# Turning the first tile with TensorE instead of a transposing DMA, in a gated graph network kernel on one core

## The chip, the cores and the metric

One NeuronCore of a Trainium2 chip runs the whole kernel. The metric is the device time in microseconds (us) of one execution, lower is better. Engines are called by their profile names: PE is TensorE (PEld its weight loads), DVE is VectorE, ACT is ScalarE, POOL is GpSimd, SP is SyncE, which issues most of the DMAs.

## The reference

128 graphs of 128 nodes with 128 features go through a layer normalization with a relu, then three layers of message passing, each with one gated recurrent cell (the same weights in all layers); the result is added to the input. Cut to what matters:

```python
h = jnp.maximum(_layernorm(x, axis=-1), 0.0)
h0 = h
A = (adj != 0)
for i in range(3):
    m = jnp.einsum('bnd,de->bne', h, weight[i])
    aggr = jnp.einsum('bst,bsd->btd', A, m)
    gi, gh = aggr @ w_ih.T + b_ih, h @ w_hh.T + b_hh      # r, z, n parts
    r, z = sigmoid(i_r + h_r), sigmoid(i_z + h_z)
    n = tanh(i_n + r * h_n)
    h = (1 - z) * n + z * h
return x + h
```

## The kernel before

**Tiles and steps.** Four graphs lie side by side in a tile of 128 partitions by 512 columns; four tiles (j = 0 to 3) are a batch, and there are eight batches. A step t is one layer of one tile: steps 0 to 3 are layer 0 of tiles 0 to 3, steps 4 to 7 layer 1, steps 8 to 11 layer 2. Values that go into a matmul are split into two float16 parts, `hi` and `lo` (part 0 and 1), and each product of the cell is three matmuls of 512 columns (hi by hi, hi by lo, lo by hi; lines L316 to L318 of the helper `product`). The layer's weight is folded into w_ih ahead of time (`fold`, three times, once for each layer), so a step is: `aggregate` (eight matmuls of 128 columns, L332), and six products, three with the recurrent weights `whh` and the state `hT`, three with the folded weights `wgi` and the aggregate `aggT`.

**Layouts.** The state is needed in two orders. The normalized first state is made in `nat` (nodes on partitions), which `aggregate` reads as it is. The recurrent products read `hT` (features on partitions). In the kernel before, all four tiles of the first batch go from `nat` to `hT` by a transposing DMA of SP (`turn_into_hT`, L252). POOL then adds both parts to a float32 copy, `h32` (`first_h32`).

**Queues.** Each engine works through a hand-written list in order, with semaphore waits between engines. For the steady part the order is given by slot functions and tables of due steps. The head (the first batch up to step 3 or so) has lists of its own, and they are what the change touches. The lists of before, in order, from about 6 us on:

- PE: twelve matmuls on zeros (`keep_warm(WARM)`), `fold(0)`, four more on zeros, `fold(1)`, `fold(2)`, four more on zeros, `aggregate` of step 0, `hidden_r(0, 0)` (the three matmuls of whh for gate r), then step 0. A step in the head (`slot` with `late=True`) is: wait for `agg_lo`, product r with wgi, (in step 0: product n with whh, and a wait for `copy_folded(1)`), product z with whh, `aggregate` of the next step, product z with wgi, wait for `reset` of DVE, product n with wgi, then for the next step product r with whh and product n with whh.
- ACT: `head_relu`, `head_first_tile` (the hi part of tile 0), `whh_hi`, four `head_norm(1, q)`, `head_first_hi(1)`, `agg_hi(0, 0)`, `wgi_hi(0)`, `copy_folded(1)`, `copy_folded(2)`, `head_norm(2, 0)`, `r_sigmoid(0, 0)`, three `head_norm(2, q)`, `agg_hi(0, 1)`, `z_sigmoid(0, 0)`, `head_first_hi(2)`, `tanh(0, 0)`, `head_norm(3, 0)`, `head_norm(3, 1)`, `r_sigmoid(0, 1)`, two `head_norm(3, q)`, `head_first_hi(3)`, `agg_hi(0, 2)`, `z_sigmoid(0, 1)`, `tanh(0, 1)`, `state_hi(0, 0)`. `head_norm(j, 0)` waits for `shifted(0, j)` of DVE.
- DVE: the lo parts of tile 0, `shifted(0, 1)`, `split_lo(0)` (lo part of whh), `head_cast(0)` (the adjacency of tile 0 to float16), two tiny bias operations, `head_stats(2)`, `head_moments(2)`, `head_first_lo(1)`, `agg_lo(0, 0)`, `split_wgi(0)`, `shifted(0, 2)`, `head_stats(3)`, `head_moments(3)`, `head_cast(1)`, `reset(0, 0)`, `shifted(0, 3)`, `head_cast(3)`, `agg_lo(0, 1)`, `head_first_lo(2)`, `new_state(0, 0)` (two operations, the second gives h), `reset(0, 1)`, `head_first_lo(3)`, `agg_lo(0, 2)`, and on. `shifted(0, j)` needs the `rstd` that POOL makes from `head_moments(j)`.
- POOL: `inverse_std` of tiles 0, 1, 2 (each a small addition and a power), `head_cast(2)`, `inverse_std` of tile 3, `first_h32(0, 0)`, `times_state(0, 0)` (z times the state, the input p of `new_state`), `first_h32(0, 1)`, `times_state(0, 1)`, `state_lo(0, 0)`, and on. The change adds nothing to this list past its first two microseconds and moves nothing in it.
- SP: the loads of the first batch, then for each tile j a wait for its lo part, `turn_into_hT(j)`, and for j = 0 and 1 a load of the next batch's x.

PE's `hidden_n` of step 1 waits for the adjacency of tile 3 (`head_cast(3)`), since that cast compares with a PSUM bank of zeros that the product overwrites.

Of the kernel before, what the change touches and what calls it, by code (L numbers as in the profile page):

```python
# [5 lines left out]
P = 128  # L6
QUAD = 4
TILE = QUAD * P
TILES = 4
# [8 lines left out]
WARM, WARM_FOLDED = 12, 4  # L18
# [66 lines left out]
def gnn_program(nc, x, x_t, adj, packed, out):  # L85
# [10 lines left out]
    with ExitStack() as ctx:  # L96
        def sbuf(name, shape, dtype=f32):
            return ctx.enter_context(nc.sbuf_tensor(name, [P, *shape], dtype))
# [4 lines left out]
        def sem(name):  # L103
            return ctx.enter_context(nc.semaphore(name))
# [20 lines left out]
        minus_half = sbuf("minus_half", [QUAD])  # L125
        eps = sbuf("eps", [QUAD])
        warm = sbuf("warm", [1])

        w_raw = sbuf("w_raw", [PACKED])
        whh = sbuf("whh", [2, GATES * P], f16)  # L130
# [44 lines left out]
        warm_made, relu_made, head_zero, head_shift, head_normed, head_hi, head_lo = (  # L175
            sem("warm_made"), sem("relu_made"), sem("head_zero"), sem("head_shift"), sem("head_normed"),
            sem("head_hi"), sem("head_lo"))
        head_mean, head_hidden, fold_copied = sem("head_mean"), sem("head_hidden"), sem("fold_copied")


# [53 lines left out]
        def _(sp):  # L234
            def load_x(b, j):
                sp.dma_start(x_nat[:, j, :], x_dram[b, j]).then_inc(x_loaded[j], 16)
# [55 lines left out]
            load_x(0, 3)  # L292
            load_adj(0, 2)
            load_adj(0, 3)
            for j in range(TILES):
                sp.wait_ge(head_lo, parts_to(j))
                turn_into_hT(j)
                if j < 2:
                    load_x(1, j)
            for t in range(FIRST):  # L300
                slot(HEAD, 0, t)
            with sp.Fori(0, batches - 3) as b:
# [9 lines left out]
        def _(pe):  # L312
# [7 lines left out]
            def aggregate(kind, b, t):  # L320
                l, j = layer_tile(t)
                if l == 0:
                    pe.wait_ge(adj_ready[j], b + (t // STEPS + 1))
                    if kind == HEAD and t < STEPS:
                        pe.wait_ge(head_lo, parts_to(j))
                    else:
                        pe.wait_ge(first_lo_ready, made_to(b + t // STEPS, j))
                else:
                    pe.wait_ge(nat_ready[j], nat_to(b, t))
                for q in range(QUAD):  # L330
                    for part in range(2):
                        last = nc.tensor.matmul(agg_ps[:, q * P:(q + 1) * P],  # L332
                                                nat[:, l, j, part, q * P:(q + 1) * P],
                                                adj16[:, j, q, :], start=(part == 0), stop=(part == 1))
                last.then_inc(agg_made, 1)
# [53 lines left out]
            def fold(l):  # L389
# [2 lines left out]
                nc.tensor.matmul(folded(l), w_raw[:, at:at + P],  # L392
                                 w_raw[:, WIH_AT:WIH_AT + GATES * P], start=True, stop=True).then_inc(w_folded, 1)

            def keep_warm(n):

                for _ in range(n):
                    nc.tensor.matmul(r_ps[:, :], aggT[:, 1, 1, 0:P], aggT[:, 1, 1, :], start=True, stop=True)
# [3 lines left out]
            pe.wait_ge(wih_loaded, 16)  # L402
            fold(0)
            keep_warm(WARM_FOLDED)
            pe.wait_ge(next_loaded, 16)
            fold(1)
            fold(2)
            keep_warm(WARM_FOLDED)
            aggregate(HEAD, 0, 0)
            pe.wait_ge(wlo_ready, 1)  # L410
            hidden_r(0, 0)
            pe.wait_ge(wlo_ready, 2)
# [17 lines left out]
        def _(act):  # L430
# [29 lines left out]
            def head_first_tile():  # L460
                act.wait_ge(relu_made, QUAD)
                act.wait_ge(rstd_ready, 1)
                for q in range(QUAD):
                    cols = slice(q * P, (q + 1) * P)
                    nc.scalar.activation(nat[:, 0, 0, 0, cols], x_nat[:, 0, cols], ACT.Copy,
                                         scale=rstd[:, 0, q:q + 1]).then_inc(head_hi, 1)

            def head_norm(j, q):
                if q == 0:
# [9 lines left out]
            def agg_hi(b, t):  # L479
                act.wait_ge(agg_made, steps_to(b, t))  # L480
                nc.scalar.activation(aggT[:, t % 2, 0, :], agg_ps[:, :], ACT.Copy).then_inc(agg_hi_ready, 1)  # L481
# [58 lines left out]
            def wgi_hi(l):  # L540
                if l:
                    act.wait_ge(fold_copied, l)
                else:
                    act.wait_ge(w_folded, 1)
                nc.scalar.activation(wgi[:, l, 0, :], w_fold[:, l - 1, :] if l else folded(0), ACT.Copy,
                                     scale=WSCALE).then_inc(whi_ready, 1)
# [11 lines left out]
            head_relu()  # L558
            head_first_tile()
            whh_hi()  # L560
            for q in range(QUAD):
                head_norm(1, q)
            head_first_hi(1)
            agg_hi(0, 0)
            wgi_hi(0)
            copy_folded(1)
            copy_folded(2)
            act.wait_ge(fold_copied, 2)
            head_norm(2, 0)
            act.wait_ge(bias_ready, 2)  # L570
            r_sigmoid(0, 0)
            for q in range(1, QUAD):
                head_norm(2, q)
            agg_hi(0, 1)
            z_sigmoid(0, 0)
            head_first_hi(2)
            tanh(0, 0)
            head_norm(3, 0)
# [27 lines left out]
        def _(dve):  # L606
# [142 lines left out]
            def head_first_tile_lo(q):  # L749
# [2 lines left out]
                nc.vector.scalar_tensor_tensor(nat[:, 0, 0, 1, cols], x_nat[:, 0, cols], rstd[:, 0, q:q + 1],  # L752
                                               nat[:, 0, 0, 0, cols], ALU.mult, ALU.subtract).then_inc(head_lo, 1)

            def head_first_lo(j):
                dve.wait_ge(head_hi, parts_to(j))
                nc.vector.tensor_tensor(nat[:, 0, j, 1, :], normed_ps[:, j % 2, :], nat[:, 0, j, 0, :],
                                        ALU.subtract).then_inc(head_lo, 1)
# [6 lines left out]
            def split_wgi(l):  # L765
                split_lo(l + 1, wgi[:, l], w_fold[:, l - 1, :] if l else folded(0))
# [8 lines left out]
            for q in range(QUAD):  # L775
                head_first_tile_lo(q)
            shifted(0, 1).then_inc(head_shift, 1)
            split_lo(0, whh, w_raw[:, WHH_AT:WHH_AT + GATES * P])
            head_cast(0)
            nc.vector.tensor_tensor(bias_rz[:, :], w_raw[:, BIAS_AT:BIAS_AT + 2],  # L780
                                    w_raw[:, BIAS_AT + GATES:BIAS_AT + GATES + 2], ALU.add).then_inc(bias_ready, 1)
            nc.vector.tensor_scalar(bias_hn[:, :], w_raw[:, BIAS_AT + GATES + 2:BIAS_AT + GATES + 3], WSCALE, None,
                                    ALU.mult).then_inc(bias_ready, 1)
            head_stats(2)
            head_moments(2)
            head_first_lo(1)
            agg_lo(0, 0)
            split_wgi(0)
            shifted(0, 2).then_inc(head_shift, 1)
            head_stats(3)  # L790
            head_moments(3)
            head_cast(1)
            dve.wait_ge(bias_ready, 2)
            dve.wait_ge(head_hidden, 1)
            reset(0, 0)
            shifted(0, 3).then_inc(head_shift, 1)
            head_cast(3)
            agg_lo(0, 1)
            head_first_lo(2)
            new_state(HEAD, 0, 0)  # L800
            reset(0, 1)
            head_first_lo(3)
            agg_lo(0, 2)
# [17 lines left out]
        def _(pool):  # L821
# [71 lines left out]

            nc.gpsimd.memset(minus_half[:, :], -0.5).then_inc(const_made, 1)
            nc.gpsimd.memset(eps[:, :], EPS).then_inc(const_made, 1)
            pool.wait_ge(const_made, 2)
            inverse_std(0, 0)
            inverse_std(0, 1)
# [48 lines left out]
```

## Time and profile before

| what | value |
|---|---|
| median of 3 runs | 439.43 us (438.54 to 439.96) |
| the profiled execution | 439.43 us, its span on the core 437.6 us |
| PE busy | 428.1 us, 98% of the span |
| DVE busy | 344.5 us, 79% |
| ACT busy | 344.1 us, 79% |
| POOL busy | 334.7 us, 76% |

The span runs from the first to the last instruction; 1.83 us of the device time lie outside it. Busy shares are means over the whole span, so they say nothing of the head by themselves. A matmul of 512 columns is shown with about 0.38 us, of which the last 0.16 us overlap the next one: back to back they start every 0.216 us. Where a row shows xN, its duration is from the first start to the last end.

### The profile page before, as it was taken

To read this page: it belongs to the slowest core of one execution; us is meant where nothing else is said; L and a number is where in the kernel's file an instruction comes from. 1 tells how busy PE (TensorE), PEld (TensorE's weight loads), DVE (VectorE), ACT (ScalarE), POOL (GpSimd) and SP (SyncE) were. 2 spreads that over 40 slices of the span, in tenths; PEclk is the share of its full clock that TensorE was granted. 3 is DMA by queue.
4 is the path that set the end of the run, shared out by engine and by line. 5 is a ranking of instruction groups with operands and counts; after the bars stand their busy time and mean duration, and the time that the engine had idled before them with its cause. 6 is when DMAs were issued, how large, how long until landed. Compare 5 with 4: busy or idle time off the path is not lost.

```text
span 437.6 us, 8225 instructions
## 1 busy us (share of the span) xinstructions
PE 428.1 (98%) x2528; PEld 214.2 (49%) x2528; DVE 344.5 (79%) x738; ACT 344.1 (79%) x621; POOL 334.7 (76%) x309
## 2 busy tenths in 40 slices
PE   8999999999999999999999999999999999999995
PEld 3445444454545555555555454545554545454542
DVE  6888896887978788787887878788797878776665
ACT  6877986888778887788878887788877888776764
POOL 2686699868797887887788787986879778786554
PEclk9999999999999999999999999999999999999999
DMA  8578543694428844387525864268542874345331
GB/s 258 109 170 205 108 115 93 165 221 112 117 73 193 215 98 120 82 213 185 115 76 134 220 149 104 89 167 215 120 120 72 190 208 81 99 96 109 85 74 72
DMA packets 120693, 59.59 MB, mean 136 GB/s; under 512 B 103520, under 2 KB 104544, under 8 KB 120672
## 3 DMA queue, kind: packets, MB, share of 16 engines
q1 hardware_dynamic: 119952, 58.48, 54.7%
q10 hardware_dynamic: 720, 0.86, 0.6%
q8 instruction: 10, 0.16, 0.2%
q14 instruction: 11, 0.09, 0.1%
HBM read 25.76 MB, written 8.39 MB: 78 GB/s over the span
## 4 chain that ended last, share of the span: by engine, by line
PE 87%; DVE 4%; POOL 3%; ACT 2%; DMA 2%; issue 1%; SPq 0%; DVEq 0%; POOLq 0%
PE agg_ps L332 9%; PE n_ps L316 9%; PE r_ps L316 9%; PE r_ps L318 9%; PE r_ps L317 9%; PE z_ps L318 8%; PE z_ps L317 8%; PE z_ps L316 8%; PE n_ps L318 8%; PE n_ps L317 8%; DMA w_raw<-in_packed 1%; POOL p_buf L869 1%; DMA hT<-nat 1%; DVE aggT L653 1%; DVE n_ps L703 1%
## 5 line engine op out<-in xcount | busy, mean ns | idle before, releaser
L869 POOL TENSOR_TENSOR p_buf<-z_buf,h 128x512 f32<-128x512 f32 x96 | 121.3, 1263 | 10.2 <-ACT z_buf L490 9.2
L850 POOL TENSOR_TENSOR hT<-h,hT 128x512 f16<-128x512 f32 x64 | 74.1, 1158 | 62.5 <-ACT hT L501 62.5
L691 DVE SCALAR_TENSOR_TENSOR n_ps<-z_buf,n_ps 128x512 f32<-128x512 f32 x95 | 66.0, 695 | 49.8 <-ACT n_ps L495 49.1
L495 ACT ACTIVATE n_ps<-n_ps,w_raw 128x512 f32<-128x512 f32 x95 | 62.9, 662 | 34.2 <-PE n_ps L318 34.2
L485 ACT ACTIVATE r_buf<-r_ps,bias_rz 128x512 f32<-128x512 f32 x96 | 66.0, 687 | 22.8 <-PE r_ps L318 19.5
L698 DVE TENSOR_TENSOR h<-p_buf,n_ps 128x512 f32<-128x512 f32 x94 | 64.6, 687 | 18.0 <-POOL p_buf L869 15.9
L653 DVE TENSOR_TENSOR aggT<-agg_ps,aggT 128x512 f16<-128x512 f32 x96 | 65.9, 686 | 15.2 <-ACT aggT L481 13.6
L703 DVE SCALAR_TENSOR_TENSOR n_ps<-n_ps,bias_hn,r_buf 128x512 f32<-128x512 f32 x95 | 71.6, 753 | 0.8 <-ACT r_buf L485 0.8
L490 ACT ACTIVATE z_buf<-z_ps,bias_rz 128x512 f32<-128x512 f32 x95 | 65.0, 684 | 1.5
L481 ACT ACTIVATE aggT<-agg_ps 128x512 f16<-128x512 f32 x96 | 56.3, 586 | 8.3 <-PE agg_ps L332 7.6
L332 PEld LDWEIGHTS agg_ps<-adj,nat 128*128 128x128 f16 x768 | 50.9, 98 | 22.7 <-DVE adj L640 0.2
L433 ACT ACTIVATE normed_ps<-x_nat,shift,rstd 128x128 f32<-128x128 f32 x124 | 56.0, 457 | 3.2 <-DVE shift L625 2.2
L332 PE MATMUL agg_ps<-adj,nat 128*128 128x128 f16 x768 | 58.5, 219 | 0.0
L501 ACT ACTIVATE hT<-h 128x512 f16<-128x512 f32 x64 | 40.2, 628 | 15.3 <-DVE h L698 15.3
L858 POOL TENSOR_TENSOR x_out<-h,x_out 128x512 f32<-128x512 f32 x30 | 38.2, 1273 | 15.2 <-DVE h L698 15.2
L316 PE MATMUL n_ps<-aggT,wgi 128*128 128x512 f16 x96 | 36.4, 379 | 1.5 <-DVE n_ps L703 1.5
L316 PE MATMUL r_ps<-hT,whh 128*128 128x512 f16 x96 | 36.4, 379 | 1.2 <-DMA hT<-nat 1.2
L830 POOL TENSOR_TENSOR h<-hT 128x512 f32<-128x512 f16 x32 | 37.3, 1167 | 0.0
L316 PE MATMUL r_ps<-aggT,wgi 128*128 128x512 f16 x96 | 36.4, 379 | 0.5 <-DVE wgi L762 0.3
L317 PE MATMUL r_ps<-aggT,wgi 128*128 128x512 f16 x96 | 36.4, 379 | 0.0
L318 PE MATMUL r_ps<-aggT,wgi 128*128 128x512 f16 x96 | 36.4, 379 | 0.0
L316 PE MATMUL z_ps<-hT,whh 128*128 128x512 f16 x96 | 36.4, 379 | 0.0
(103 smaller groups left out, 821.8 us busy)
## 6 DMA issues: line engine op xcount, KB each, us to landing
adj_raw<-in_adj SPq DMA_DIRECT2D x32, 256.0 KB, 3.1
x_out<-in_x_t SPq DMA_DIRECT2D x32, 256.0 KB, 2.9
out<-x_out SPq DMA_DIRECT2D x31, 256.0 KB, 2.2
x_nat<-in_x SPq DMA_DIRECT2D x29, 256.0 KB, 2.9
nat<-hT SPq DMA_TRANSPOSE x64, 3.1
hT<-nat SPq DMA_TRANSPOSE x32, 3.2
x_nat<-in_x ACTq DMA_DIRECT2D x2, 128.0 KB, 2.9
x_nat<-in_x SPq DMA_DIRECT2D x2, 128.0 KB, 2.6
```

The lines of the kernel that those rows point to most:

```text
L316: nc.tensor.matmul(ps, w[:, 0, cols], h[:, 0, :], start=first, stop=False, skip_group_check=onto)
L317: nc.tensor.matmul(ps, w[:, 0, cols], h[:, 1, :], start=False, stop=False, skip_group_check=onto)
L318: return nc.tensor.matmul(ps, w[:, 1, cols], h[:, 0, :], start=False, stop=last, skip_group_check=onto)
L332: last = nc.tensor.matmul(agg_ps[:, q * P:(q + 1) * P], nat[:, l, j, part, q * P:(q + 1) * P], adj16[:, j, q, :], start=(part == 0), stop= ...
L485: nc.scalar.activation(r_buf[:, t % 2, :], r_ps[:, :], ACT.Sigmoid, bias=bias_rz[:, 0:1], scale=1 / WSCALE).then_inc(r_ready, 1)
L490: nc.scalar.activation(z_buf[:, t % 2, :], z_ps[:, :], ACT.Sigmoid, bias=bias_rz[:, 1:2], scale=1 / WSCALE).then_inc(z_ready, 1)
L653: nc.vector.tensor_tensor(aggT[:, t % 2, 1, :], agg_ps[:, :], aggT[:, t % 2, 0, :], ALU.subtract).then_inc(agg_lo_ready, 1)
L691: nc.vector.scalar_tensor_tensor(n_ps[:, p, :], z_buf[:, p, :], 1.0, n_ps[:, p, :], ALU.subtract, ALU.mult).then_inc(q_ready, 1)
L698: nc.vector.tensor_tensor(target, p_buf[:, p, :], n_ps[:, p, :], ALU.subtract).then_inc(h_ready, 1)
L703: nc.vector.scalar_tensor_tensor(n_ps[:, t % 2, :], n_ps[:, t % 2, :], bias_hn[:, :], r_buf[:, t % 2, :], ALU.add, ALU.mult).then_inc(rgh_ ...
L850: nc.gpsimd.tensor_tensor(hT[:, l + 1, j, 1, :], h32[:, l + 1, j, :], hT[:, l + 1, j, 0, :], ALU.subtract).then_inc(lo_ready, 1)
L869: made = nc.gpsimd.tensor_tensor(p_buf[:, p, cols], z_buf[:, p, cols], h32[:, l, j, cols], ALU.mult)
```

## The change

The first tile of the first batch is no longer turned by DMA. PE multiplies each of its eight 128 by 128 blocks (four graphs, two parts) with an identity matrix, the hi part into the PSUM bank `r_ps`, the lo part into a half of `n_ps`; ACT copies the one and DVE the other to `hT`, each with 8 of the 16 counts that the readers wait for. POOL makes the identity at the start. `aggregate` of step 0 goes ahead of `fold(1)` and `fold(2)`, the second group of four matmuls on zeros goes away, and the lists of ACT, DVE and SP in the head are put in a new order.

```diff
+        ident = sbuf("ident", [P], f16)
@@ SP
-            for j in range(TILES):
+            for j in range(1, TILES):
                 sp.wait_ge(head_lo, parts_to(j))
                 turn_into_hT(j)
-                if j < 2:
-                    load_x(1, j)
+                if j < 3:
+                    load_x(1, j - 1)
@@ PE
+            def turn_first_tile():
+                for part, bank, made in ((0, r_ps[:, :], head_hi), (1, n_ps[:, 0, :], head_lo)):
+                    pe.wait_ge(made, QUAD)
+                    for q in range(QUAD):
+                        cols = slice(q * P, (q + 1) * P)
+                        last = nc.tensor.matmul(bank[:, cols], nat[:, 0, 0, part, cols], ident[:, :], start=True, stop=True)
+                    last.then_inc(head_turned, 1)
...
             fold(0)
             keep_warm(WARM_FOLDED)
+            pe.wait_ge(ident_made, 2)
+            turn_first_tile()
+            aggregate(HEAD, 0, 0)
             pe.wait_ge(next_loaded, 16)
             fold(1)
             fold(2)
-            keep_warm(WARM_FOLDED)
-            aggregate(HEAD, 0, 0)
@@ ACT
+            def head_turned_hi():
+                act.wait_ge(head_turned, 1)
+                nc.scalar.activation(hT[:, 0, 0, 0, :], r_ps[:, :], ACT.Copy).then_inc(first_T_ready[0], 8)
...
             whh_hi()
-            for q in range(QUAD):
+            wgi_hi(0)
+            head_turned_hi()
+            head_norm(1, 0)
+            agg_hi(0, 0)
+            for q in range(1, QUAD):
                 head_norm(1, q)
             head_first_hi(1)
-            agg_hi(0, 0)
-            wgi_hi(0)
             copy_folded(1)
             copy_folded(2)
-            act.wait_ge(fold_copied, 2)
-            head_norm(2, 0)
             act.wait_ge(bias_ready, 2)
             r_sigmoid(0, 0)
-            for q in range(1, QUAD):
-                head_norm(2, q)
             agg_hi(0, 1)
             z_sigmoid(0, 0)
+            act.wait_ge(fold_copied, 2)
+            for q in range(QUAD):
+                head_norm(2, q)
             head_first_hi(2)
             tanh(0, 0)
             head_norm(3, 0)
@@ DVE
+            def head_turned_lo():
+                dve.wait_ge(head_turned, 2)
+                nc.vector.tensor_copy(hT[:, 0, 0, 1, :], n_ps[:, 0, :]).then_inc(first_T_ready[0], 8)
...
             shifted(0, 1).then_inc(head_shift, 1)
+            head_cast(0)
+            head_turned_lo()
             split_lo(0, whh, w_raw[:, WHH_AT:WHH_AT + GATES * P])
-            head_cast(0)
...
+            agg_lo(0, 0)
+            split_wgi(0)
+            head_first_lo(1)
             head_stats(2)
             head_moments(2)
-            head_first_lo(1)
-            agg_lo(0, 0)
-            split_wgi(0)
-            shifted(0, 2).then_inc(head_shift, 1)
-            head_stats(3)
-            head_moments(3)
             head_cast(1)
             dve.wait_ge(bias_ready, 2)
             dve.wait_ge(head_hidden, 1)
             reset(0, 0)
-            shifted(0, 3).then_inc(head_shift, 1)
+            shifted(0, 2).then_inc(head_shift, 1)
+            head_stats(3)
+            head_moments(3)
             head_cast(3)
             agg_lo(0, 1)
             head_first_lo(2)
             new_state(HEAD, 0, 0)
+            shifted(0, 3).then_inc(head_shift, 1)
             reset(0, 1)
@@ POOL
+            nc.gpsimd.memset(ident[:, :], 0.0).then_inc(ident_made, 1)
+            pool.wait_ge(ident_made, 1)
+            nc.gpsimd.affine_select(out=ident[:, :], in_=ident[:, :], compare_op=ALU.not_equal, fill=1.0,
+                                    base=0, pattern=[[-1, P]], channel_multiplier=1).then_inc(ident_made, 1)
```

## Rows read from the trace of the kernel before

**Rows 1.** Busy time of each engine by stretch of the span, granted clock, DMA share

```profile
12.00:25.00 13.00, 11.91 (x66) 5.31 (x67) 11.23 (x24) 11.39 (x24) 8.88 (x9) 1.00 0.46 91
25.00:40.00 15.00, 15.00 (x95) 7.66 (x94) 12.98 (x35) 11.82 (x22) 11.72 (x12) 1.00 0.81 191
40.00:60.00 20.00, 19.39 (x113) 9.16 (x111) 16.96 (x39) 16.84 (x34) 14.66 (x17) 1.00 0.55 126
60.00:80.00 20.00, 18.87 (x118) 9.35 (x116) 15.29 (x35) 15.14 (x28) 18.22 (x15) 1.00 0.41 103
150.00:200.00 50.00, 50.00 (x298) 25.19 (x297) 40.24 (x87) 40.67 (x74) 40.57 (x36) 1.00 0.57 139
```

**Rows 2.** PE in order of time in the head: start us, us, operation [idle before]

```profile
1.19 5.30 PE L398 MATMUL r_ps<-aggT 128*128 128x512 f16 x12 [1.19 <-DVE aggT L768]
7.70 1.03 PE L398 MATMUL r_ps<-aggT 128*128 128x512 f16 x4
8.77 0.91 PE L392 MATMUL z_ps<-w_raw 128*128 128x384 f32 x2
11.03 0.61 PE L332 MATMUL agg_ps<-adj,nat 128*128 128x128 f16 x8
13.52 0.39 PE L316 MATMUL r_ps<-aggT,wgi 128*128 128x512 f16 x1 [0.27 <-DVE wgi L762]
21.12 0.39 PE L316 MATMUL n_ps<-aggT,wgi 128*128 128x512 f16 x1
26.02 0.39 PE L316 MATMUL n_ps<-aggT,wgi 128*128 128x512 f16 x1
27.96 0.38 PE L316 MATMUL r_ps<-aggT,wgi 128*128 128x512 f16 x1
```

**Rows 3.** ACT in order of time in the head

```profile
7.92 1.61 ACT L433 ACTIVATE normed_ps<-x_nat,shift,rstd 128x128 f32<-128x128 f32 x4
9.56 0.60 ACT L477 ACTIVATE nat<-normed_ps 128x512 f16<-128x512 f32 x1
12.54 0.50 ACT L550 ACTIVATE w_fold<-z_ps 128x384 f32<-128x384 f32 x1
14.44 0.69 ACT L485 ACTIVATE r_buf<-r_ps,bias_rz 128x512 f32<-128x512 f32 x1 [0.35 <-PE r_ps L318]
17.83 0.66 ACT L495 ACTIVATE n_ps<-n_ps,w_raw 128x512 f32<-128x512 f32 x1
```

**Rows 4.** DVE in order of time in the head

```profile
8.46 0.69 DVE L640 TENSOR_TENSOR adj<-adj_raw,n_ps 128x512 f16<-128x512 int32 x1
9.20 0.86 DVE L738 BATCH_NORM_STATS2 stats<-x_nat 128x6 f32<-128x128 f32 x4
10.10 0.38 DVE L619 BATCH_NORM_AGGREGATE mean_var<-stats 128x2 f32<-128x6 f32 x4
12.31 0.69 DVE L653 TENSOR_TENSOR aggT<-agg_ps,aggT 128x512 f16<-128x512 f32 x1 [1.25 <-ACT aggT L481]
12.91 0.55 DVE L762 SCALAR_TENSOR_TENSOR wgi<-fold_ps,wgi 128x384 f16<-128x384 f32 x1
15.27 0.76 DVE L703 SCALAR_TENSOR_TENSOR n_ps<-n_ps,bias_hn,r_buf 128x512 f32<-128x512 f32 x1
16.16 1.11 DVE L625 SCALAR_TENSOR_TENSOR shift<-mean_var,rstd 128x4 f32<-128x4 f32 x1
```

**Rows 5.** POOL in order of time in the head

```profile
10.84 1.01 POOL L826 TENSOR_TENSOR rstd<-var_eps,minus_half 128x4 f32<-128x4 f32 x1
11.82 1.94 POOL L844 TENSOR_SCALAR adj<-adj_raw 128x512 f16<-128x512 int32 x1
16.10 1.16 POOL L830 TENSOR_TENSOR h<-hT 128x512 f32<-128x512 f16 x1
17.53 1.27 POOL L869 TENSOR_TENSOR p_buf<-z_buf,h 128x512 f32<-128x512 f32 x1 [0.27 <-ACT z_buf L490]
```

**Rows 6.** DMA issues of the stretch 11 to 12 us: us from issue to landing

```profile
hT<-nat SPq DMA_TRANSPOSE x1, 3.2
```

More of the change, by code:

```diff
@@ L177, in gnn_program @@
             sem("head_hi"), sem("head_lo"))
+        ident_made, head_turned = sem("ident_made"), sem("head_turned")
         head_mean, head_hidden, fold_copied = sem("head_mean"), sem("head_hidden"), sem("fold_copied")
```

## The prediction

> **What bounds the kernel now.** I read first the busy time by stretches. From 80 us to the tail PE has no idle time (the row of 150 to 200 us stands for them); of 40 to 80 us it idles 1.7 us, of 25 to 40 us nothing, of 12 to 25 us 1.1 us [rows 1]. So past the head PE sets the pace, everything there is paced by PE's own products, and a change of the head moves the end by as much as it moves PE's first uninterrupted product. That product in the trace is r of step 3 at 27.96 us [rows 2]. The question is therefore only: when do PE's products of steps 1, 2 and 3 start after the change? For that I read the four engines in order of time from 7 to 28 us and take a duration for every kind of instruction from them [rows 2 to 5], then walk through the new lists. Hand-overs cost 0.03 us from ACT to DVE or back (1.61 us after 7.92 is 9.53, the next begins at 9.56 [rows 3]) and 0.06 us to PE. On ACT and DVE an instruction begins about 0.08 us ahead of the end shown for the one in front (12.91 against 12.31 + 0.69 [rows 4]). Four matmuls on zeros take 1.03 us, so they start every 0.216 us and a product of three takes 0.65 us; eight matmuls of 128 columns take 0.61 us, 0.46 us of PE's time and 0.16 us until the last lands [rows 2]. I use these throughout; times are on the trace's axis.
>
> **The turning itself.** PE's four matmuls on zeros end at 7.70 + 4 x 0.216 = 8.57; both parts of tile 0 are there by then. The trace holds no multiplication by an identity; the eight matmuls of `aggregate` have the same shape and type, and I price the turning like them: 8.57 to 9.03, its hi half landed at 8.96, its lo half at 9.19. The identity costs a memset and a select on POOL at about 1 us. No such select is in the trace. Below, it costs nothing, since POOL has nothing to do until 4.7 us; above, even at the 1.94 us of POOL's longest instruction [rows 5] it is done by 3 us. Nothing, then; without this cover it would delay tile 0's rstd by its own length. `head_cast(0)` ran at 8.46 without waiting [rows 4], so its data are there by then; it moves ahead of `split_lo`, ends between 9.02 and 9.15, and `aggregate` of step 0 runs 9.08 to 9.54 (11.03 before). ACT's copy of the turned hi part (0.59, like the other copies of 512 columns [rows 3]) ends at 9.56, DVE's (0.6 to 0.69 by its nearest row, `agg_lo`) at 9.8 to 9.9; both are ahead of their first reader.
>
> **Step 0 starts earlier.** The two folds take 0.7 us each (8.77 and its successor [rows 2]) and end at 10.9. `hidden_r` of step 0 follows, to 11.55. ACT: `head_norm(1, 0)` to 9.95, `agg_hi(0)` 9.88 to 10.46. DVE: `split_lo` and biases to 10.5, `agg_lo(0)` 10.49 to 11.18, `split_wgi(0)` to 11.65. Product r of step 0 starts at 11.71, against 13.52: 1.8 us gained, by the turning, the aggregate's place and the dropped zeros together.
>
> **What was moved behind it.** That gain is paid for in DVE's and ACT's lists. ACT does three `head_norm(1, q)` to 11.60 (three quarters of 1.61), `head_first_hi(1)` 11.63 to 12.23, two copies of folds (0.50 each) to 13.07, `r_sigmoid(0)` 12.99 to 13.68. DVE does `head_first_lo(1)` 12.26 to 12.92 and only then the statistics of tile 2, 12.84 to 13.71, and its moments to 14.13 (0.86 and 0.38 [rows 4]): they ended at 10.48 before, so they are 3.65 us later. `head_cast(1)` 14.05 to 14.72, `reset(0)` 14.64 to 15.40. PE waits for this cast: `aggregate` of step 1 at 14.78 to 15.24, z with wgi to 15.89, n with wgi to 16.53. Tile 1's transposing DMA is issued at 12.95 and lands 3.2 us later [rows 6], at 16.15, so `hidden_r` of step 1 runs 16.53 to 17.18 without a wait. DVE: `shifted(2)` at 15.48 (tile 2's rstd is POOL's of 14.16 + 0.28 + 1.01 = 15.45), statistics and moments of tile 3 to 16.84, `head_cast(3)` to 17.43; with it PE's `hidden_n` of step 1 runs 17.49 to 18.14, and product r of step 1 starts at 18.14. SP's loads for the next batch move from 9.2 and 12.4 us to about 14 and 21 us and are first read past 25 us: nothing.
>
> **POOL, which nobody moved, is now late.** It makes rstd of tile 2 by 15.45, then `head_cast(2)` (1.94) to 17.37, rstd of tile 3 (0.28 + 1.01) to 18.60, `first_h32(0)` (1.16) to 19.70, `times_state(0)` (1.27 [rows 5]) to 20.94. So h of step 0 is made at 20.97 to 21.66. ACT's side is ready sooner: `agg_hi(1)` to 16.02, `z_sigmoid(0)` to 16.77, four `head_norm(2, q)` to 18.30, `head_first_hi(2)` to 18.93, `tanh(0)` (0.66 [rows 3]) to 19.50, and the first half of `new_state` to 20.24. Between 20.24 and 20.97 DVE waits for POOL.
>
> **The new wait.** `shifted(0, 3)` now stands behind `new_state(0, 0)` in DVE's list, while ACT's `head_norm(3, 0)` and `(3, 1)`, which need it, still stand ahead of `r_sigmoid(0, 1)`. Everything of step 1 that follows hangs on it: ACT's queue behind that wait is r_sigmoid(1), agg_hi(2), z_sigmoid(1), tanh(1); DVE's reset(1) waits for the first; PE's product n of step 1 for reset(1). `shifted(3)` is issued at 21.58. In the trace the same tiny instruction took 1.11 us when it was issued at 16.16 just behind POOL's `first_h32(0)` (16.10 to 17.26 [rows 4, 5]), although it is worth 0.15 us elsewhere. POOL runs `first_h32(1)` from 20.9 to 22.05, so I end the shift at 22.1 instead of 21.73. The Trainium skill, "GPSIMD Engine Reference", section "Key points", says that POOL shares its SBUF interfaces with DVE and contends with instructions of two SBUF inputs; `shifted` has two, and the row at 16.16 agrees; without the rule's hold the sum would be 0.37 us smaller. Two norms take 0.85, to 22.97; `r_sigmoid(1)` (0.69) 22.89 to 23.58; `reset(1)` (0.76) 23.62 to 24.38. PE's product n of step 1 starts at 24.44, against 21.12: 3.3 us late. PE has finished z with wgi at 20.8 and idles 3.6 us there.
>
> **What comes back.** n, hidden r and hidden n run to 26.38. ACT behind r_sigmoid(1): two norms to 24.37, `head_first_hi(3)` to 25.0, `agg_hi(2)` to 25.5; DVE's `agg_lo(2)` to 26.31; product r of step 2 at 26.38. z with whh, aggregate, z with wgi end at 28.77; `z_sigmoid(1)` and `tanh(1)` end at 26.70, POOL's p of step 1 at 27.41, h at 28.14, reset(2) at 28.82; product n of step 2 at 28.88, against 26.02. From there PE has no wait: 0.65 for each of n, hidden r and hidden n leads to product r of step 3 at 30.82, against 27.96. The state's transposed copy for step 4 is issued at 28.55 and there by about 31.7, ahead of its reader at 32.1. The sum is 30.82 - 27.96 = +2.86 us. The idle 1.7 us of 40 to 80 us stay: their chain of waits leads back to PE's own earlier products. The profiled execution took 439.43 us, which is also the median; 439.43 + 2.86 = 442.3 us.
>
> **The rivals.** (a) The POOL part of the walk is too long, by a free POOL or by shorter hand-overs. Then the chain over tanh(0) decides: h from 20.27, shift without a hold, product n of step 1 at 23.4, and by the same steps n of step 2 at 27.8: +1.8 us, 441.2. For it speaks that POOL's times are rough; against it, 0.7 us of margin between 20.94 and 20.24. (b) PE's clock falls in the 3.6 us idle. The first twelve matmuls of the kernel, after an idle PE, take 5.30 us, one every 0.43 us, which is the 1.2 GHz level, and later ones 0.216, the 2.4 GHz level [rows 2]. If PE has to start so again, twelve matmuls cost 12 x 0.21 = 2.5 us more: 444.8. Against it speaks that no idle stretch of before is near 3.6 us, so that no row shows a fall inside the kernel. The Trainium skill, "TensorE: Matmul & The Clock Gate", section "Why this matters for your kernels", warns that long idle gaps between bursts of matmuls bring the slow clock back; by it the 444.8 would hold, and no row of the trace before bears it out. (c) The lateness is taken up later: PE's 1.7 us of stalls in 40 to 80 us [rows 1] are there because POOL, ACT and DVE fall behind. If the long wait of PE lets them catch up so far that these stalls vanish, 2.86 - 1.7 = 1.2 is left, 440.6, no difference that can be told. Against it, PE is held by the same queues, and their backlog begins again with PE. (d) Faster: the 1.8 us gained at step 0 stay to the end, 437.6. It decides at `shifted(3)`: it has to be made by 18.8 (22.1 less 3.3), which needs h of step 0 by 18.7; for POOL that would be two or three of its instructions (1.94, 1.29 and 1.16) out of the way and for ACT the four norms of tile 2 behind tanh(0). For it speaks only that my walk could have a false order; against it, every one of these stands in a fixed list.
>
> **How the numbers follow.** Chances: forecast 0.56, (a) 0.17, (b) 0.12, (c) 0.08, (d) 0.07. A measurement of this kernel tells about 0.3%, 1.3 us, from no change. The forecast, (a) and (b) are slower by more than that: 0.85; (c) is within: 0.08; (d) is faster: 0.07. The range leaves out (c) and (d) and reaches over (a) and (b) with a little beyond: 440.6 to 444.9. The likeliest case's own range is 441.6 (no hold of the shift, shorter queues on POOL) to 443.2 (longer hand-overs in a chain of some twelve).
>
> **What would show it.** Right: product r of step 0 near 11.7 us; statistics of tile 2 on DVE near 12.8 us; POOL's `times_state(0)` ending near 21 us; ACT idle ahead of `head_norm(3, 0)` for some 2.5 us, ended by DVE's shift; PE idle of some 3.6 us ahead of product n of step 1, ended by reset(1); product r of step 3 near 30.8 us; and the same stalls after it. It would be wrong if the turning were much dearer than 8 x 57 ns, if loads landed later than before so that `head_cast(0)` held PE, if the matmuls behind the idle stretch started every 0.43 us, or if PE's idle time past 30 us differed from before.

## The result, and the profile after

The changed kernel takes 444.33 us (median of six, 443.85 to 446.73) against 439.26 (median of six, 438.54 to 440.13): ratio 1.0117, interval 1.0094 to 1.0140, 5.1 us slower. A second series gave 444.42 against 439.05, ratio 1.0108 (1.0076 to 1.0139). The forecast of 442.3 had the sign; it was 2 us short, and the case that came is rival (b), PE's clock falling in the idle stretch.

The page of the changed kernel's first profile (446.73 us, the slowest of its six): busy time and share of each engine, and PE's clock in forty slices.

```profile
span 444.9 us, 8240 instructions
PE 429.3 (96%) x2532; PEld 214.9 (48%) x2532; DVE 344.7 (77%) x739; ACT 345.3 (78%) x622; POOL 335.1 (75%) x311
PEclk8989999999999999999999999999999999999999
```

The work is the same, PE's 98% are 96% of a longer span, and two slices have a clock below 9. PE in order of time, for [rows 2]:

```profile
1.19 4.14 PE L411 MATMUL r_ps<-aggT 128*128 128x512 f16 x12 [1.19 <-DVE aggT L792]
9.23 1.83 PE L411 MATMUL r_ps<-aggT 128*128 128x512 f16 x4
11.34 0.61 PE L336 MATMUL agg_ps<-adj,nat 128*128 128x128 f16 x8
14.09 0.39 PE L320 MATMUL r_ps<-aggT,wgi 128*128 128x512 f16 x1
27.26 0.39 PE L320 MATMUL n_ps<-aggT,wgi 128*128 128x512 f16 x1 [3.75 <-DVE n_ps L723]
27.92 0.63 PE L320 MATMUL r_ps<-hT,whh 128*128 128x512 f16 x1
28.35 0.63 PE L321 MATMUL r_ps<-hT,whh 128*128 128x512 f16 x1
35.24 0.38 PE L320 MATMUL r_ps<-aggT,wgi 128*128 128x512 f16 x1
```

Step 0 begins at 14.09, later than before: in this execution the load of the weights for fold(0) landed late, PE idled 2.46 us for it and the four matmuls on zeros at 9.23 ran at half pace. That part is an accident (see the repeat below). The rest is not: from product r of step 0 to product n of step 1 it is 13.17 us against 7.60 (21.12 - 13.52 [rows 2]), with 3.75 us of idle PE at its end (3.9 us if one counts from the moment at which the next matmul could have started, 0.216 us after the last; idle stretches are counted so from here on), and behind it the matmuls start every 0.43 us. The chain that ended last, cut from 14 to 28 us (start, us, what):

```profile
14.62 0.69 DVE nat L781
15.31 0.79 DVE stats L758 x4
16.87 1.01 POOL rstd L851
17.88 1.91 POOL adj L869
20.04 1.04 POOL rstd L851
21.08 1.14 POOL h L855
22.35 1.28 POOL p_buf L894
23.68 0.48 issue
24.16 0.69 DVE h L718
24.96 0.85 ACT normed_ps L447 x2
25.80 0.62 ACT r_buf L503
26.44 0.77 DVE n_ps L723
27.26 0.39 PE n_ps L320
```

These are, in order, `head_first_lo(1)`, the late statistics of tile 2, POOL's five instructions, h of step 0, (the shift, hidden in the step from 24.16 to 24.96), two norms of tile 3, `r_sigmoid(1)`, `reset(1)`, PE. Who waited for whom (us in total, times, longest us) confirms the wait that was new. It is the second line, ACT's two waits for a shift, the longest 3.1 us; the first line is POOL waiting behind it for z of step 1:

```profile
POOL p_buf L894 <- ACT z_buf L508: 4.2, 1, 4.2
ACT normed_ps L447 <- DVE shift L645: 3.7, 2, 3.1
```

**A measure without the start.** Starts differ between executions of one kernel, and past the head all are alike: from product n of step 4 to the end of the span it is 402.3 us before (437.6 - 35.33) and after (444.9 - 42.61), and 402.2 to 402.3 in all but one of the profiles below (402.8 in the kernel without the hold). So everything is decided by then, and I compare the **head**: product r of step 0 to product n of step 4. It is 21.81 us before, 28.52 after. "n1" is the part of it up to product n of step 1: 7.60 and 13.17.

### The profile page after: what moved, and what is told of

The parts are those of the page before. It is cut to its first block, busy times and chain, and to the rows that moved or that the text cites. A ratio compares the mean times of both kernels' runs of the same rounds, so it can differ in the third digit from the quotient of the medians.

```text
span 444.9 us, 8240 instructions
## 1 busy us (share of the span) xinstructions
PE 429.3 (96%) x2532; PEld 214.9 (48%) x2532; DVE 344.7 (77%) x739; ACT 345.3 (78%) x622; POOL 335.1 (75%) x311
## 4 chain that ended last, share of the span: by engine, by line
PE 85%; DVE 5%; POOL 4%; ACT 3%; DMA 1%; issue 1%; SPq 0%; POOLq 0%; DVEq 0%; ACTq 0%
PE n_ps L320 9%; PE agg_ps L336 9%; PE r_ps L320 8%; PE n_ps L322 8%; PE r_ps L321 8%; PE n_ps L321 8%; PE r_ps L322 8%; PE z_ps L322 8%; PE z_ps L321 8%; PE z_ps L320 8%; POOL p_buf L894 1%; DMA w_raw<-in_packed 1%; ACT normed_ps L447 1%; DVE h L718 1%; DVE n_ps L723 1%
## 5 line engine op out<-in xcount | busy, mean ns | idle before, releaser
L718 DVE TENSOR_TENSOR h<-p_buf,n_ps 128x512 f32<-128x512 f32 x94 | 64.6, 687 | 19.2 <-POOL p_buf L894 17.1
L673 DVE TENSOR_TENSOR aggT<-agg_ps,aggT 128x512 f16<-128x512 f32 x96 | 65.9, 687 | 14.0 <-ACT aggT L499 12.3
L320 PE MATMUL n_ps<-hT,whh 128*128 128x512 f16 x96 | 36.5, 381 | 0.6 <-DVE adj L660 0.6
L320 PE MATMUL r_ps<-aggT,wgi 128*128 128x512 f16 x96 | 36.7, 382 | 0.4
L321 PE MATMUL r_ps<-hT,whh 128*128 128x512 f16 x96 | 36.6, 382 | 0.0
L322 PE MATMUL r_ps<-hT,whh 128*128 128x512 f16 x96 | 36.6, 382 | 0.0
L320 PE MATMUL r_ps<-hT,whh 128*128 128x512 f16 x96 | 36.6, 382 | 0.0
```

What stands on the lines that cost most here:

```text
L320: nc.tensor.matmul(ps, w[:, 0, cols], h[:, 0, :], start=first, stop=False, skip_group_check=onto)
L321: nc.tensor.matmul(ps, w[:, 0, cols], h[:, 1, :], start=False, stop=False, skip_group_check=onto)
L322: return nc.tensor.matmul(ps, w[:, 1, cols], h[:, 0, :], start=False, stop=last, skip_group_check=onto)
L673: nc.vector.tensor_tensor(aggT[:, t % 2, 1, :], agg_ps[:, :], aggT[:, t % 2, 0, :], ALU.subtract).then_inc(agg_lo_ready, 1)
L718: nc.vector.tensor_tensor(target, p_buf[:, p, :], n_ps[:, p, :], ALU.subtract).then_inc(h_ready, 1)
```

## The experiments

**The changed kernel once more.**

> The changed kernel itself once more, beside the others on one chip, for a second profile. In the first profile the load of the folded weights landed 1 us later than in the kernel before, PE idled 2.5 us ahead of fold(0) and step 0 began at 14.1 in place of 11.7. Theory 1 (that late load is an accident of that execution and no part of the change): 444.3, step 0 at 11.7 to 12.3 as in the two experiments with the same start, the idle stretch ahead of product n of step 1 and the slow matmuls behind it both there. Theory 2 (the change makes it): step 0 at 14 again.

444.42 us. Step 0 begins at 12.51, the head is 28.49 us, n1 13.15. Theory 1 holds, with step 0 a little past the 11.7 to 12.3 expected: the late start was of that execution, the head is of the change. Stretches of this second profile (us, then busy time of PE, PEld, DVE, ACT, POOL, granted clock, DMA share, GB/s):

```profile
22.00:26.00 4.00, 0.34 (x2) 0.21 (x3) 1.52 (x3) 2.61 (x6) 1.13 (x2) 1.00 0.52 113
26.00:30.00 4.00, 4.00 (x13) 1.47 (x11) 2.67 (x4) 2.33 (x5) 2.69 (x3) 0.58 0.35 68
40.00:60.00 20.00, 19.52 (x114) 9.33 (x113) 16.37 (x47) 17.05 (x35) 12.34 (x14) 1.00 0.70 152
60.00:80.00 20.00, 19.78 (x120) 9.75 (x119) 17.01 (x33) 16.04 (x30) 18.43 (x18) 1.00 0.39 100
80.00:110.00 30.00, 28.96 (x174) 14.51 (x172) 23.35 (x51) 24.42 (x45) 23.71 (x22) 1.00 0.79 176
```

PE's busy share falls to nothing for 3.9 us, and the four microseconds behind have a granted clock of 0.58. Past 40 us PE idles 0.48 + 0.22 + 1.04 = 1.7 us, as before [rows 1]; the stall that stood at 76.9 us now lies past 80. So rival (c) is dead: none of the loss was taken up.

**PE's idle time filled.**

```diff
+                    if kind == HEAD and t == 1:
+                        fill_idle(14)     # 14 matmuls of 512 columns into fold_ps
                     pe.wait_ge(rgh_ready, steps_to(b, t))
```

> The changed kernel with fourteen matmuls of 512 columns on a free PSUM bank (fold_ps, long read by then) put into PE's idle time ahead of product n of step 1; nothing else is changed. They take 14 x 0.216 = 3.0 us of an idle stretch of 3.6 us or more. Theory 1 (the idle stretch costs PE its fast clock: the eight matmuls behind it started every 0.43 us, 8 x 0.21 = 1.7 us): the matmuls behind it start every 0.216 us and the time is 1.7 us under the changed kernel's, 442.6. Theory 2 (the slow matmuls are hidden, since PE waits for other engines there anyway): 444.3, as the changed kernel.

443.55 us, ratio to the kernel before 1.0092 (1.0072 to 1.0113). Head 27.46 us against 28.49 to 28.52, n1 13.15 as without the filling.

```profile
21.31 3.19 PE L413 MATMUL fold_ps<-hT 128*128 128x512 f16 x14
25.21 0.39 PE L320 MATMUL n_ps<-aggT,wgi 128*128 128x512 f16 x1 [0.71 <-DVE n_ps L730]
25.87 0.38 PE L320 MATMUL r_ps<-hT,whh 128*128 128x512 f16 x1
35.17 0.39 PE L320 MATMUL n_ps<-aggT,wgi 128*128 128x512 f16 x1 [0.37 <-DVE n_ps L730]
```

No slow matmul behind the idle stretch (0.38 us each), so the idle time did bring the slow clock. But only 1.0 us of the expected 1.7 comes back: with PE fast again, a new wait appears at 35.17, and both theories were half right. The 1.0 us is read from the traces: the median is 0.8 to 0.9 us under the changed kernel's, 0.9 above the 442.6 expected, and the intervals of the two ratios overlap. The new wait comes from DVE:

```profile
31.43 1.27 POOL L901 TENSOR_TENSOR p_buf<-z_buf,h 128x512 f32<-128x512 f32 x1
31.67 1.44 DVE L793 SCALAR_TENSOR_TENSOR wgi<-w_fold,wgi 128x384 f16<-128x384 f32 x1 [0.48 <-ACT wgi L570]
```

`split_wgi(1)` is worth 0.55 us [rows 4] and takes 1.44, ending 0.4 us after POOL's instruction does. More of this below.

**The shift alone put back.**

```diff
             head_first_lo(2)
+            shifted(0, 3).then_inc(head_shift, 1)
             new_state(HEAD, 0, 0)
-            shifted(0, 3).then_inc(head_shift, 1)
             reset(0, 1)
```

> The changed kernel with shifted(0, 3) of DVE moved back ahead of new_state(0, 0), nothing else changed. Theory 1 (the loss comes from ACT's queue behind the wait for this shift, and the slow clock from the idle time that it makes): ACT's r_sigmoid of step 1 is 2 us sooner, PE's idle ahead of product n of step 1 is 1.6 us in place of 3.6, the clock stays, product r of step 3 is 0.7 us later than in the kernel before: 440.0. Theory 2 (the loss comes from the turning itself and from what stands ahead of it, the shift only being a symptom): 443 or more.

442.17 us, ratio 1.0060 (1.0038 to 1.0082): 2.2 us of the 5.1 are gone, and the median is 2.2 us above the 440.0 expected. In the trace the walk holds where it was made:

```profile
19.24 0.33 DVE L645 SCALAR_TENSOR_TENSOR shift<-mean_var,rstd 128x4 f32<-128x4 f32 x1
22.48 0.39 PE L320 MATMUL n_ps<-aggT,wgi 128*128 128x512 f16 x1 [1.62 <-DVE n_ps L723]
30.91 0.62 PE L336 MATMUL agg_ps<-adj,nat 128*128 128x128 f16 x8 [0.69 <-DMA nat<-hT]
```

Product n of step 1 was worked out at 22.39 and is at 22.48; n1 is 11.04, the idle stretch 1.8 us, the clock stays, the head 25.56. What the expectation lacked is the next wait: the state's transposing DMA for step 4 took 4.8 us in place of 3.0 and PE lost 0.9 us there. That makes this execution's 441.10; why the median of the seven is 1.1 us longer still, no trace shows.

**The shift alone moved, in the kernel before.**

```diff
             reset(0, 0)
-            shifted(0, 3).then_inc(head_shift, 1)
             head_cast(3)
...
             new_state(HEAD, 0, 0)
+            shifted(0, 3).then_inc(head_shift, 1)
```

> The kernel before (first tile turned by DMA, all lists as before) with one edit: shifted(0, 3) of DVE moved behind new_state(0, 0). Theory 1 (this wait is part of the loss, of itself worth what POOL does not add): r_sigmoid of step 1 behind h of step 0 (20.4), product n of step 1 at 22.85 in place of 21.12, product r of step 3 1.35 us later, no slow clock: 440.6. Theory 2 (the shift's place matters only with the turning): 439.3, as before.

441.26 us, ratio 1.0036 (1.0019 to 1.0052); n1 8.88 for 7.60, head 23.34 for 21.81: +1.5 us. That this is near the 1.35 worked out for product r of step 3 is luck: up to there it is 0.8 us (29.55 - 14.28 against 27.96 - 13.52), since product n of step 1 came 1.3 us later and not 1.7, and 0.7 us more is lost behind it, mostly in the same wait for the state's DMA. The move of one instruction of 0.15 us costs 1.9 us of the median by itself, without the turning, and 2.2 with it.

**POOL's list.**

```diff
+            first_h32(0, 0)
+            head_cast(2)
             inverse_std(0, 2)
-            head_cast(2)
             inverse_std(0, 3)
-            first_h32(0, 0)
             times_state(HEAD, 0, 0)
```

> The changed kernel with one edit in POOL's list: first_h32(0, 0) and head_cast(2), whose data are there by 10 to 11 us, go ahead of inverse_std of tile 2, where POOL idles for 7 us. Theory 1 (POOL's chain behind the late statistics of tile 2 makes p of step 0 late, the shift waits for h): p is made by 19.4, h waits for tanh(0) alone, product n of step 1 is at 23.4 in place of 24.5 to 25.2, the idle stretch 2.5 us in place of 3.6 to 3.9, the clock stays: 441.6. Theory 2 (POOL is beside the point): 444.3.

442.29 us, ratio 1.0062 (1.0038 to 1.0085): n1 10.95, head 26.29. POOL's chain was worth 2.2 us of the head.

```profile
17.91 1.26 POOL L894 TENSOR_TENSOR p_buf<-z_buf,h 128x512 f32<-128x512 f32 x1
20.50 0.15 DVE L645 SCALAR_TENSOR_TENSOR shift<-mean_var,rstd 128x4 f32<-128x4 f32 x1
23.00 0.53 PE L320 MATMUL n_ps<-aggT,wgi 128*128 128x512 f16 x1 [2.33 <-DVE n_ps L723]
24.17 0.63 PE L320 MATMUL r_ps<-hT,whh 128*128 128x512 f16 x1
23.00:26.00 3.00, 3.00 (x8) 1.14 (x9) 1.98 (x3) 2.67 (x5) 1.35 (x2) 0.52 0.25 49
```

p is there at 19.2 and h waits for tanh alone, as expected. But the clock did not stay, against the expectation: behind 2.5 us of idle PE the granted clock is 0.52. The filling was tried here too, with nine matmuls in place of fourteen:

> The changed kernel with POOL's new order and nine matmuls of 512 columns on a free PSUM bank in what is left of PE's idle time ahead of product n of step 1 (2.5 us there, nine take 1.95). Theory 1 (in the kernel with POOL's new order the idle stretch of 2.5 us was enough to bring the slow clock, eight matmuls at 0.43 us): no matmul behind it at 0.43 us, and the 1.7 us come back, less 0.5 to 0.9 us of waits at step 3 that show once PE is fast again: 441.3, 1.0 us under that kernel. Theory 2 (the slow matmuls of that profile are of one execution only): 442.3, as that kernel.

441.84 us, ratio 1.0068 (1.0041 to 1.0096); head 25.26 for 26.29, no matmul at 0.43 us, and again a wait of 0.5 us at product n of step 3 once PE is fast. The medians differ by 0.5 us only, and by the ratios (1.0068 and 1.0062) there is no gain; the 1.0 us is read from the traces.

**The old lists with the turning.** DVE and ACT get back the places of before for the statistics, shifts and norms of tiles 2 and 3.

```diff
+            head_stats(2)
+            head_moments(2)
             agg_lo(0, 0)
             split_wgi(0)
             head_first_lo(1)
-            head_stats(2)
-            head_moments(2)
+            shifted(0, 2).then_inc(head_shift, 1)
+            head_stats(3)
+            head_moments(3)
             head_cast(1)
             reset(0, 0)
+            shifted(0, 3).then_inc(head_shift, 1)
...
```

> The turning by PE and the early aggregate as in the changed kernel, but the statistics of tiles 2 and 3, both shifts and the norms of tile 2 in the places that they had before; only agg_lo(0), split_wgi(0) and first_lo(1) stand in another order. Theory 1 (the lists are all of the loss, the turning and its copies cost nothing): step 0 starts some 0.5 us sooner than before, PE then waits for head_cast(1) as before, and for tile 2's transposing DMA as before: 439.4, within 0.5 of the kernel before. Theory 2 (the turning costs by itself): 441 or more.

439.66 us, ratio 1.0008 (0.9990 to 1.0026): no difference from the kernel before. Step 0 begins 0.56 us sooner (12.96), the head is 22.61 for 21.81, and they nearly cancel. So the turning and the early aggregate together cost and bring nothing that this measurement can tell (its interval reaches to 0.26%, 1.1 us); the loss is in the lists.

**Can the turning pay?** Three more kernels with the turning, and one without it, looked for a version that beats the one before. The first has new lists, here by the names of their entries, cut to what is new:

```text
@@ DVE: ..., split_wgi(0), head_stats(2), head_first_lo(1), head_moments(2), head_cast(1), reset(0, 0),
+  head_cast(3), shifted(0, 2), agg_lo(0, 1), head_stats(3), head_moments(3), head_first_lo(2),
+  shifted(0, 3), reset(0, 1), new_state(HEAD, 0, 0)
@@ ACT: ..., agg_hi(0, 1), 4 x head_norm(2), head_first_hi(2),
+  z_sigmoid(0, 0), tanh(0, 0), r_sigmoid(0, 1), 4 x head_norm(3), head_first_hi(3)
```

> The turning by PE kept, POOL's list as in the experiment before, and the lists of DVE and ACT written anew so that no wait of the head stands ahead of work that PE needs sooner: statistics of tile 2 straight behind split_wgi(0), cast of tile 1 ahead of statistics of tile 3, norms of tile 2 ahead of z_sigmoid(0), r_sigmoid(1) ahead of the norms of tile 3, reset(1) ahead of new_state(0). Theory 1 (turning and early aggregate are worth something if the lists let it through): step 0 at 11.7, tile 2's transposing DMA issued by 18.3 in place of 19.1, product r of step 3 0.4 to 0.8 us ahead of the kernel before: 438.7. Theory 2 (the turning cannot pay, since the other tiles' DMAs set the head's end): 439.3 or more.

440.70 us, ratio 1.0037 (1.0018 to 1.0057), head 24.09: not Theory 1's number. It lies in the "439.3 or more" of Theory 2, but by 1.4 us, and the median is above that of the old lists too, so something else takes part. Two tiny instructions of DVE stand out:

```profile
9.64 1.40 POOL L853 TENSOR_TENSOR h<-hT 128x512 f32<-128x512 f16 x1 [2.06 <-DVE hT L775]
9.95 1.11 DVE L803 TENSOR_TENSOR bias_rz<-w_raw 128x2 f32<-128x2 f32 x1
18.97 1.27 POOL L892 TENSOR_TENSOR p_buf<-z_buf,h 128x512 f32<-128x512 f32 x1
19.04 1.23 DVE L643 SCALAR_TENSOR_TENSOR shift<-mean_var,rstd 128x4 f32<-128x4 f32 x1 [0.23 <-POOL rstd L849]
```

Both are worth 0.15 us, both end just behind POOL's instruction (11.04 and 20.24). That was put to the test. The addition of the biases moves ahead of `head_cast(0)`, and for tile 3 alone the shift is made in another way:

```diff
+    nc.vector.tensor_scalar(fold_ps[:, MEAN_AT:MEAN_AT + QUAD], mean_var[:, j, :, 0], -1.0, None, ALU.mult)
...
-    nc.vector.scalar_tensor_tensor(shift[:, j, :], mean_var[:, j, :, 0], -1.0, rstd[:, j, :], ...)
+    nc.vector.scalar_tensor_tensor(shift[:, j, :], fold_ps[:, MEAN_AT:MEAN_AT + QUAD], 1.0, rstd[:, j, :], ...)
```

> The rewritten lists with two edits against POOL holding DVE. In their trace the tiny addition of the biases took 1.11 us at 9.95 (POOL's first_h32 ran from 9.64 to 11.04) and shifted(0, 3) 1.23 us at 19.04 (POOL's times_state ran from 18.97 to 20.24); both read two tensors from SBUF. Here the biases are added ahead of head_cast(0), when POOL is idle, and the negated mean of tile 3 is first written to free columns of a PSUM bank, so that the shift reads one tensor from PSUM and one from SBUF. Theory 1 (an instruction of DVE with two tensors in SBUF is held until POOL's tensor-tensor instruction ends): both take 0.15 us, step 0 starts 0.6 us sooner, product r of step 2 a further 0.5 us sooner, 439.9, 0.8 us under the rewritten lists. Theory 2 (any instruction of DVE on a small tile is held, or the wait is another): the shift takes 1 us again, at most 0.5 us better.

439.94 us, ratio 1.0011 (0.9996 to 1.0026).

```profile
8.08 0.16 DVE L812 TENSOR_TENSOR bias_rz<-w_raw 128x2 f32<-128x2 f32 x1
19.34 1.27 POOL L904 TENSOR_TENSOR p_buf<-z_buf,h 128x512 f32<-128x512 f32 x1
19.77 0.16 DVE L654 SCALAR_TENSOR_TENSOR shift<-fold_ps,rstd 128x4 f32<-128x4 f32 x1 [0.54 <-POOL rstd L861]
```

The shift with one input in PSUM takes 0.16 us in the middle of POOL's instruction (19.34 to 20.61). Theory 1 holds for the hold. Ahead of product r of step 0 PE waits 0.2 us in place of 0.9, though step 0 begins at 12.60 (12.24 with the hold), since the folds ended later in this execution. The median came 0.8 us down as expected, but the intervals overlap, and in this profile PE's wait of 1.4 us for tile 2's DMA ate most of the gain (head 23.49): the hold is shown, its worth of 0.8 us is not.

> The turning by PE with the old lists (the third experiment), and two edits: POOL's list as in the experiment on POOL's order, and the cast of tile 1 ahead of the statistics of tile 3, for which PE waited 0.74 us. Theory 1: that wait goes, PE meets the next one at tile 2's transposing DMA, which is issued as before: 439.2, 0.0 to 0.4 us better than the third experiment. Theory 2 (the two edits reach the end in full): 438.7.

439.52 us, ratio 1.0013 (0.9990 to 1.0037). The kernel has a third edit that the expectation does not name: `head_cast(3)` ahead of `shifted(0, 3)`. Its profile (441.69, among its slowest) can't show the 0.4 us. The addition of the biases was held again (1.11 us at 10.87), product r of step 0 waited until 14.33, and behind these 2.3 us of idle PE the clock fell too, after six matmuls at full speed:

```profile
14.33 0.39 PE L320 MATMUL r_ps<-aggT,wgi 128*128 128x512 f16 x1 [2.14 <-DVE wgi L786]
15.50:19.00 3.50, 3.50 (x16) 1.76 (x15) 3.30 (x13) 2.72 (x6) 1.21 (x2) 0.52 0.69 152
```

By the medians neither theory is told from the other. The last experiment changes the kernel before, without the turning:

```diff
             reset(0, 0)
+            head_cast(3)
             shifted(0, 3).then_inc(head_shift, 1)
-            head_cast(3)
             agg_lo(0, 1)
```

> The kernel before (first tile turned by DMA) with one edit: head_cast(3) of DVE ahead of shifted(0, 3), which took 1.11 us at 16.16 and made head_cast(3), agg_lo(1), head_first_lo(2) and the transposing DMA of tile 2 late, for which PE waited at 22.3. Theory 1 (that hold sets the end of the head of the kernel before): first_lo(2) waits only for ACT, the DMA is issued 0.4 us sooner, product r of step 3 0.4 us sooner: 438.7, the best of all here, though hardly to be told from 439.1 by its time. Theory 2 (tile 2's DMA is not what PE waits for): no change in PE's products.

439.96 us, ratio 1.0008 (0.9994 to 1.0022). In the kernel before the shift was held 1.11 us [rows 4]; here, behind the cast, 0.74, and the cast is no longer behind it:

```profile
15.94 0.74 DVE L625 SCALAR_TENSOR_TENSOR shift<-mean_var,rstd 128x4 f32<-128x4 f32 x1
17.93 0.38 PE L316 MATMUL r_ps<-aggT,wgi 128*128 128x512 f16 x1
21.91 0.39 PE L316 MATMUL r_ps<-hT,whh 128*128 128x512 f16 x1 [0.77 <-DMA hT<-nat]
```

The DMA of tile 2 is issued 5.17 us after product r of step 0 (18.11 - 12.94) where it was 5.58 (19.10 - 13.52), as expected, but landed 3.8 us later in place of 3.2: the head is 21.98, no gain. No version was faster than the kernel before: the medians of the four nearest are 439.52 to 439.96, those of the kernel before beside them 439.05 to 439.40.

## Why the prediction was right, and where it was short

The direction and the place of the loss were right, and 444.3 lies in the range of 440.6 to 444.9; but it is outside the 441.6 to 443.2 of the likeliest case, and inside the whole range only because that reached over rival (b), which had a chance of 0.12. One of the prediction's own signs of being wrong came, matmuls every 0.43 us behind the idle stretch. That (b)'s 444.8 is so near is luck as well: it took the clock's price too high and two other terms too low.

The repeat's profile against the kernel before is +5.6 us (443.2 - 437.6), the forecast +2.86. (This execution took 445.03, 0.6 us above the median.) By the walk's own steps:

- **Step 0 starts earlier**: 1.8 us worked out, 1.0 measured (13.52 - 12.51). The lists are as predicted; the loads of the weights (fold(0) at 7.70 for 6.79) and of the adjacency (`head_cast(0)` at 9.16 for 8.46) landed later in that execution. In four profiles with this start step 0 began at 11.44, 12.06, 12.51 and 14.09, in three with the old one at 12.94, 13.52 and 14.28. The walk took one favourable landing for both. 0.8 us of the shortfall.
- **The turning** was priced right: eight matmuls take 0.45 us of PE (10.89 to 11.34 in the first profile), ACT's copy 0.60, DVE's 0.69, the identity's select 0.29 on an idle POOL. The old lists with the turning show that it is free, as far as 1.1 us can be told.
- **The moved statistics and POOL's chain**: statistics of tile 2 were to be 1.13 us after product r of step 0 and are (13.64 - 12.51); POOL's five instructions follow one another as written. The experiment on POOL's list gives their worth, 2.2 us of the head, and settles rival (a): POOL's chain does decide in the changed kernel, and with that chain gone product n of step 1 comes 11.0 us after product r of step 0, where (a) had put it at 11.7.
- **The wait for the shift**: place and queue were right, and the size to 0.4 us. From product r of step 0 to product n of step 1 12.73 us were worked out and 13.15 measured. Three differences make the 0.4 us: POOL's p was written 0.3 us later (small hand-overs between its instructions), DVE did not begin h for 0.5 us though p had been written (the "issue" of the chain), and the 0.37 us of hold were not there. The hold of the shift behind POOL's `first_h32(1)` did not show: h was late by just so much that POOL was done (24.72 in the first profile) when the shift began at 24.77. That the hold's 0.37 covered most of h's delay in the sum was an accident. Alone, in the kernel before, this wait costs 1.9 us of the median, in the changed one 2.2.
- **What comes back** is the step that failed: the term for PE's clock behind the idle stretch was put at nothing. It fell: seven to eight matmuls at 0.43 us, 1.59 us more from product n of step 1 to product r of step 3 (7.97 us for 6.38). The argument against rival (b) was that no row of before shows a fall behind an idle stretch; absence of such a row says nothing, since no idle stretch of before comes near this one. Twelve percent was far too little for it. Its price was too high the other way: 1.7 us in place of 2.5, of which 1.0 reach the end, the rest covers waits of PE that come up as soon as it is fast. The Trainium skill, "TensorE: Matmul & The Clock Gate", section "Why this matters for your kernels", warns of long idle gaps between bursts. The trace agrees, with 0.58 granted behind 3.9 us; and it was so behind shorter ones too, with 0.52 behind 2.5 and behind 2.3 us.
- **The later stalls** are still there, 1.7 us, so (c) is out; (d) is out by the chain.

Start 0.8, wait 0.4 and clock 1.6 make the 2.8 us between the forecast and this profile at product r of step 3 (33.63 against 30.82).

The walk ended at product r of step 3, and that was too soon for the experiments: three of the first four expectations missed a wait of 0.5 to 0.9 us just behind it (the state's DMA, `reset(3)` behind a held `split_wgi(1)`).

## What to carry to other kernels

An instruction of 0.15 us that another engine's queue stands behind is worth what that queue is worth: when lists are put in a new order, look for the last small result (a shift, a bias) made behind a long wait and read ahead of work that doesn't need it. A stage that moves later on one engine makes the untouched engine behind it late too: here POOL's list had to follow, and nobody moved it. And where a change makes an engine idle for longer than it ever did before, the clock behind it is a term of the sum, to be bounded by the start's own slow matmuls.

## What the runs showed of the hardware

In these traces an instruction of DVE that reads two tensors from SBUF does not run beside POOL's tensor-tensor instruction of 128x512: issued while that runs, it ends 0.01 to 0.4 us after it. Seen at 1.11, 1.23, 1.11 and 1.44 us for instructions worth 0.15 (three) and 0.55 us, and taken away (0.16 us beside a running POOL instruction) by moving one input to PSUM. The kernel before shows it all along: its shift takes 1.05 us at 50.00, where POOL's p runs from 49.76 to 51.03, and 0.15 us at 13.38, beside POOL's cast of the adjacency (a TENSOR_SCALAR, 11.82 to 13.76). The Trainium skill, "GPSIMD Engine Reference", section "Key points", says that the two engines share SBUF interfaces and that POOL contends with DVE instructions of two SBUF inputs; these traces agree for POOL's tensor-tensor instructions. It goes the other way too: in the kernel with POOL's new order `first_h32(0)` took 1.40 us for 1.16 where it was issued at 9.46 beside DVE's `split_lo(0)` (9.29 to 9.84). Why DVE's h began 0.5 us after its last input in the changed kernel and in the filled one, but 0.1 us after it in the one with the shift ahead, stays open; it was not tried by itself. PE's slow level came in the head behind 3.9, 2.5 and 2.3 us of idle PE and not behind 1.8 or 1.5 us (granted 1.00 in both); behind the first two it was gone after seven or eight matmuls of 512 columns.
